# Residual, second layer norm and FFN of an AdaLN transformer block kept channels-on-partitions

**Profiler page.** One profiled execution on the slowest core, in us unless ns is written; L12 is line 12 of the kernel. 1 busy time (PEld: TensorE's weight loads), 2 busy tenths in 40 slices (PEclk: granted clock), 3 DMA queues, 4 the chain that ended last, 5 costly groups with the idle time before them and its releaser, 6 DMA issues.

```text
span 1032.8 us, 13028 instructions
## 1 busy us (share of the span) xinstructions
PE 1007.9 (98%) x5213; PEld 830.4 (80%) x5213; DVE 659.0 (64%) x830; ACT 312.8 (30%) x468; POOL 235.5 (23%) x181
## 2 busy tenths in 40 slices
PE   4999999999999999999999999999999999999996
PEld 3867678889888888889898788888888888888885
DVE  5966767598543685543858557866686687477622
ACT  2424334132431322422253423413441433143300
POOL 0000000423202122020312033343333323232411
PEclk9999999999999999999999999999999999999998
DMA  9997764765104353033344146646562755464321
GB/s 365 404 332 287 262 229 145 282 233 191 49 8 165 114 204 122 1 117 129 142 156 140 47 153 234 229 145 222 190 213 92 249 171 183 137 228 154 113 79 65
DMA packets 54428, 180.23 MB, mean 175 GB/s; under 512 B 5872, under 2 KB 6432, under 8 KB 54368
## 3 DMA queue, kind: packets, MB, share of 16 engines
q1 hardware_dynamic: 45152, 146.33, 41.4%
q0 software_dynamic: 9072, 33.03, 8.5%
q10 hardware_dynamic: 144, 0.03, 0.0%
HBM read 145.72 MB, written 33.64 MB: 174 GB/s over the span
## 4 chain that ended last, share of the span: by engine, by line
PE 95%; DMA 2%; DVE 1%; SPq 1%; ACT 0%; issue 0%; DVEq 0%; ACTq 0%
PE pairA L1420 8%; PE pairA L1421 8%; PE pairA L1422 8%; PE pairD L1420 7%; PE pairD L1421 7%; PE pairD L1422 7%; PE pairC L1420 7%; PE pairC L1421 7%; PE pairC L1422 7%; PE pairB L1420 6%; PE pairB L1422 6%; PE pairB L1421 6%; DMA w_raw<-in_wqkv 2%; PE pairB L1625 1%; PE pairB L1552 1%; PE pairC L1465 1%
## 5 line engine op out<-in xcount | busy, mean ns | idle before, releaser
L956 POOL TENSOR_TENSOR res<-res,row_bc 128x1024 f32<-128x1024 f32 x32 | 83.7, 2627 | 87.7 <-DMA res<-x_dram 79.0
L943 POOL TENSOR_TENSOR xr<-xr,row_bc 128x1024 f32<-128x1024 f32 x32 | 81.4, 2551 | 90.4 <-DMA xr<-in_x 89.9
L1420 PE MATMUL pairD<-w_hi,h_hi 128*128 128x256 f32 (+1 forms) x256 | 87.0, 340 | 0.0
L1421 PE MATMUL pairD<-w_lo,h_hi 128*128 128x256 f32 (+1 forms) x256 | 86.6, 338 | 0.0
L1422 PE MATMUL pairD<-w_hi,h_lo 128*128 128x256 f32 (+1 forms) x256 | 86.3, 337 | 0.0
L948 POOL DMA_DIRECT2D x_dram<-xr x32 | 18.2, 568 | 259.2 <-DVE xr L1326 259.2
L1117 ACT ACTIVATE w_hi<-w_sum 128x1024 fp32r<-128x1024 f32 x32 | 33.9, 1059 | 118.9 <-DVE w_sum L1370 118.6
L1421 PE MATMUL pairA<-w_lo,h_hi 128*128 128x256 f32 (+1 forms) x192 | 65.0, 338 | 0.0
L1420 PE MATMUL pairA<-w_hi,h_hi 128*128 128x256 f32 (+1 forms) x192 | 64.8, 338 | 0.0
L1422 PE MATMUL pairA<-w_hi,h_lo 128*128 128x256 f32 (+1 forms) x192 | 64.8, 337 | 0.0
L1420 PE MATMUL pairC<-w_hi,h_hi 128*128 128x512 f32 x160 | 63.1, 394 | 0.0
(11 more groups left out here) (358 smaller groups left out, 2551.9 us busy)
## 6 DMA issues: line engine op xcount, KB each, us to landing
wm<-in_wmod SPq DMA_DIRECT2D x40, 512.0 KB, 5.6
xr<-in_x SPq DMA_DIRECT2D x34, 512.0 KB, 3.9
z_cols<-in_x_cols SPq DMA_DIRECT2D x32, 512.0 KB, 6.1
x_dram<-xr POOLq DMA_DIRECT2D x32, 512.0 KB, 3.2
xs<-x_dram SPq DMA_DIRECT2D x32, 512.0 KB, 4.4
w2t<-in_w2t SPq DMA_DIRECT2D x32, 512.0 KB, 4.4
res<-x_dram SPq DMA_DIRECT2D x32, 512.0 KB, 6.4
out_y<-res POOLq DMA_DIRECT2D x31, 512.0 KB, 3.2
```

The lines of the kernel that those rows point to most:

```text
L943: nc.gpsimd.tensor_tensor(xt, xt, row_bc[:, :], ALU.add).then_inc(residual_made, 1)
L956: nc.gpsimd.tensor_tensor(rt, rt, row, ALU.add).then_inc(residual2_made, 1)
L1420: nc.tensor.matmul(out, left[0], right[0], start=first, stop=False, skip_group_check=True)
L1421: nc.tensor.matmul(out, left[0], right[1], start=False, stop=False, skip_group_check=True)
```

**Starting point.**

| | before |
|---|---|
| time, median of 3 | 1035.38 us (1035.36 to 1035.47) |
| profiled execution, span | 1032.8 us |
| PE (TensorE) busy | 1007.9 us, 98% |
| PEld (weight loads, beside PE) | 830.4 us, 80% |
| DVE (VectorE) busy | 659.0 us, 64% |
| ACT (ScalarE) busy | 312.8 us, 30% |
| POOL (GpSimd) busy | 235.5 us, 23% |
| share of the ending chain on PE | 95% |

**Reference program.**

```python
mod = (_silu(L0_c) @ L0_wmod).reshape(B, 6, 1, -1)
sa, ca, ga, sb, cb, gb = (mod[:, k] for k in range(6))
ga = (2 * (ga >= 0) - 1) * jnp.maximum(jnp.abs(ga), 0.25)      # gb likewise
h = _layernorm(x) * (1 + ca) + sa
q, k, v = split(h @ Wqkv + bqkv)
attn = softmax(q @ k.T / sqrt(256)) @ v
x = x + ga * (attn @ Wo + bo)                                   # x1, the residual
h = _layernorm(x) * (1 + cb) + sb                               # LN2
x = x + gb * (h @ weight.T + bias + (h @ A[i].T) @ Bw[i].T)     # FFN
```

**Patch.** x1, LN2's tiles and the output keep channels on partitions (`x1_dram` and `out_y` become [sequence, half, 128, 8, 512]; the host turns the output back). 512 tokens are one chunk, eight in all.

- O swaps its operands (the weight `wo` stationary, attention's output moving), with as many matmuls of the same size. The softmax's 1/sum no longer fits behind O, so ScalarE applies it to the probabilities (PN) ahead of their transposes. The gate `ga` is now a per-partition scalar, so `wo` is loaded and split once and not four times; bqkv's part for V goes into OH and OL.
- LN2: T is gone, with the row transposes RT and the steps TWM and TWT. Sums over channels: an add over the 8 channel tiles (R1: on GpSimd for chunks 0 and 1, one `tensor_reduce` on VectorE for the others), a split into high and low, then two matmuls against a matrix of 1/1024 (SM). Centring Z2 (GpSimd for chunks 0 and 1, else VectorE), squares on ScalarE (SQ), their addition on VectorE (SA2), two more matmuls (SV), rstd by Ln and Exp on ScalarE (RT2), scaling (ZN), scale and shift (AF), split (HI2, LO2).
- FFN: F swaps its operands, with as many matmuls. Gate and bias are one ScalarE step (FE), the residual is added on GpSimd (FP); for the last half tiles one VectorE operation (FL) stands in for two.
- GpSimd's `xr + row` becomes PB, of the same size; between PB of batch 3 lie R1 and Z2 of chunks 0 and 1. All lists of steps are new.

```diff
-                elif what == "T":
-                    n, half = i
-                    pe.wait_ge(x_normed, 2 * n + 2)
-                    for cc in range(4):
-                        for k in range(2):
-                            ct = 4 * half + cc
-                            last = nc.tensor.transpose(ps[:, (2 * cc + k) * P:(2 * cc + k + 1) * P],
-                                                       xs[:, k, ct * P:(ct + 1) * P], ident)
-                    last.then_inc(h_turned, 1)
+                elif what in ("SM", "SV"):
+                    n = i[0]
+                    pe.wait_ge(sum_lo_made, 2 * n + 1 + (what == "SV"))
+                    nc.tensor.matmul(ps[:, 0:CHUNK], mean_of[:, :], s_hi[:, :], start=True, stop=False)
+                    nc.tensor.matmul(ps[:, 0:CHUNK], mean_of[:, :], s_lo[:, :], start=False, stop=True).then_inc(sum_spread, 1)
...
                     for ct in range(4 * (s % 2), 4 * (s % 2) + 4):
                         last = product3(ps[:, t * BANK:(t + 1) * BANK],
-                                        both(h_hi[j], h_lo[j], ct, slice((2 * p + t) * P, (2 * p + t + 1) * P)),
-                                        both(w2_hi[h], w2_lo[h], ct, slice(None)), ct == 0, ct == CT - 1)
+                                        both(w2_hi[h], w2_lo[h], ct, slice((2 * p + t) * P, (2 * p + t + 1) * P)),
+                                        both(h_hi[n % 2], h_lo[x_slot(n)], ct, slice(None)), ct == 0, ct == CT - 1)
...
+        def sum_ready(eng, n):
+            eng.wait_ge(ld_x1[x_slot(n)], 16 * (n // 3 + 1))
+            if n == 0:
+                eng.wait_ge(k_done, 4 * B)
+                eng.wait_ge(q_done, 4 * B)
+                eng.wait_ge(v_done, 4 * B)
+            else:
+                eng.wait_ge(sum_lo_made, 2 * n)
...
+                elif what == "R1":            # GpSimd, chunks 0 and 1
+                    n = i[0]
+                    sum_ready(pool, n)
+                    zt = z_cols[x_slot(n)]
+                    for ct in range(1, CT):
+                        if ct > 1:
+                            pool.wait_ge(partly_summed, (CT - 2) * R1_POOL.index(n) + ct - 1)
+                        nc.gpsimd.tensor_tensor(s_sum[:, :], zt[:, 0, :] if ct == 1 else s_sum[:, :], zt[:, ct, :],
+                                                ALU.add).then_inc(sum_made if ct == CT - 1 else partly_summed, 1)
...
+                elif what == "PN":            # ScalarE
+                    b, t = i
+                    act.wait_ge(r_total_made, QT * b + t + 1)
+                    act.wait_ge(exp_made, QT * b + t + 1)
+                    nc.scalar.activation(probs[:, t % 2, :], probs[:, t % 2, :], ACT.Copy,
+                                         scale=r_total[:, t:t + 1]).then_inc(prob_made, 1)
...
+                elif what == "RT2":           # ScalarE
+                    nc.scalar.activation(spread2[:, :], ps[:, 0:CHUNK], ACT.Ln, bias=eps[:, 0:1]).then_inc(log_made, 1)
+                    act.wait_ge(log_made, n + 1)
+                    nc.scalar.activation(spread2[:, :], spread2[:, :], ACT.Exp, scale=-0.5).then_inc(rstd2_made, 1)
...
+                elif what == "R1":            # VectorE, the other chunks
+                    n = i[0]
+                    sum_ready(dve, n)
+                    nc.vector.tensor_reduce(s_sum[:, :], z_cols[x_slot(n)][:, :, :].rearrange("p c n -> p n c"), AX_X,
+                                            ALU.add).then_inc(sum_made, 1)
...
+POOL_ORDER = [
...
+    ("X1S", 2, 1), ("PB", 2, 2), ("PB", 2, 3), ("X1S", 2, 2), ("PB", 2, 4), ("X1S", 2, 3), ("X1S", 2, 4),
+    ("PB", 2, 5), ("X1S", 2, 5), ("PB", 2, 6), ("PB", 2, 7), ("X1S", 2, 6), ("X1S", 2, 7), ("PB", 3, 0), ("PB", 3, 1),
+    ("R1", 0), ("Z2", 0, 0), ("Z2", 0, 1), ("Z2", 0, 2), ("Z2", 0, 3), ("R1", 1), ("X1S", 3, 0), ("X1S", 3, 1),
+    ("PB", 3, 2), ("PB", 3, 3), ("X1S", 3, 2), ("X1S", 3, 3), ("Z2", 1, 0), ("Z2", 1, 1), ("PB", 3, 4), ("Z2", 1, 2),
+    ("Z2", 1, 3), ("X1S", 3, 4), ("PB", 3, 5), ("X1S", 3, 5), ("PB", 3, 6), ("PB", 3, 7), ("X1S", 3, 6),
```

More of the change, by code:

```diff
@@ L30 @@
 ROWS = 4
+RES = 4
+R1_POOL = (0, 1)
 GA_ROW, BO_ROW, GB_ROW, BIAS_ROW = range(ROWS)
@@ L36 @@
 LAST = B - 1
+PE_ORDER = [
[133 rows of a table added]
+]
+ACT_ORDER = [
[104 rows of a table added]
+]
+DVE_ORDER = [
[114 rows of a table added]
+]
+SP_ORDER = [
+    ("LN", 0, 0), ("LN", 0, 1), ("LN", 0, 2), ("LN", 0, 3), ("Lid",), ("Lwm", 0, 0), ("Lwm", 0, 1), ("LT", 0, 0, 0),
+    ("LWq", 1, 0), ("LT", 0, 0, 1), ("Lwm", 0, 2), ("Lwm", 0, 3), ("LWq", 2, 0), ("LT", 0, 0, 2), ("Lwm", 0, 4),
+    ("Lwm", 0, 5), ("LWq", 1, 1), ("LT", 0, 0, 3), ("Lwm", 0, 6), ("Lwm", 0, 7), ("LWq", 2, 1), ("LN", 0, 4),
+    ("LN", 0, 5), ("LN", 0, 6), ("LN", 0, 7), ("LT", 0, 1, 0), ("LT", 0, 1, 1), ("LT", 0, 1, 2), ("LT", 0, 1, 3),
+    ("LWq", 0, 0), ("LWq", 0, 1), ("Lwm", 1, 0), ("Lwm", 1, 1), ("Lwm", 1, 2), ("Lwm", 1, 3), ("LN", 1, 0),
+    ("Lwm", 1, 4), ("Lwm", 1, 5), ("Lwm", 1, 6), ("Lwm", 1, 7), ("LN", 1, 1), ("Lwm", 2, 0), ("Lwm", 2, 1),
+    ("Lwm", 2, 2), ("Lwm", 2, 3), ("LN", 1, 2), ("LT", 1, 0, 0), ("LT", 1, 0, 1), ("LT", 1, 0, 2), ("LT", 1, 0, 3),
+    ("Lwm", 2, 4), ("Lwm", 2, 5), ("LN", 1, 3), ("Lwm", 2, 6), ("Lwm", 2, 7), ("LN", 1, 4), ("Lwm", 3, 0),
+    ("Lwm", 3, 1), ("SW", 1, 0), ("Lwm", 3, 2), ("Lwm", 3, 3), ("LN", 1, 5), ("LBC", 1, 0), ("Lwm", 3, 4),
+    ("Lwm", 3, 5), ("Lwm", 3, 6), ("Lwm", 3, 7), ("LN", 1, 6), ("Lwm", 4, 0), ("Lwm", 4, 1), ("LN", 1, 7),
+    ("Lwm", 4, 2), ("Lwm", 4, 3), ("LN", 2, 0), ("Lwm", 4, 4), ("Lwm", 4, 5), ("LW",), ("SW", 1, 1), ("Lwm", 4, 6),
+    ("Lwm", 4, 7), ("LN", 2, 1), ("LBC", 1, 1), ("Lwm", 5, 0), ("Lwm", 5, 1), ("Lwm", 5, 2), ("Lwm", 5, 3),
+    ("LN", 2, 2), ("Lwm", 5, 4), ("Lwm", 5, 5), ("Lwm", 5, 6), ("Lwm", 5, 7), ("LN", 2, 3), ("LN", 2, 4),
[11 rows of a table added]
+    ("LRES", 0, 0, 0, 0), ("LRES", 0, 0, 0, 1), ("LRES", 0, 1, 0, 0), ("LRES", 0, 1, 0, 1), ("LW2", 0, 6),
[8 rows of a table added]
+    ("LRES", 3, 0, 0, 1), ("LW2", 3, 5), ("LRES", 3, 1, 0, 0), ("LRES", 3, 1, 0, 1), ("LW2", 3, 6),
+    ("LRES", 3, 0, 1, 0), ("LW2", 3, 7), ("LRES", 3, 0, 1, 1), ("LRES", 3, 1, 1, 0), ("LRES", 3, 1, 1, 1),
+]
+POOL_ORDER = [
[24 rows of a table added]
+]
 def host_constants():
@@ L527, in build_block @@
             wo_lo = sb("wo_lo", [P, DT, H], F32R, at=first)
+            mod_rows = sb("mod_rows", [P, H], at=first)
             probs = sb("probs", [P, 2, S], at=first)
-            row_bc = sb("row_bc", [P, H], at=first)
-            mod_rows = row_bc
             xr = sb("xr", [P, 2, H], at=first)
@@ L545, in build_block @@
         wm = [wm_pair[i // 2][:, i % 2, :] for i in range(8)]
-        wo_raw = [xr, probs, probs, probs]
+        wo_raw = xr
         rows_at = [xs[:, 0, :], probs[:, 0, :], probs[:, 1, :], xr[:, 0, :], xr[:, 1, :]]
+        with ExitStack() as early:
+            z_cols.append(sb("z2_cols", [P, CT, CHUNK], at=early))
+        h_lo.append(sb("h2_lo", [P, CT, CHUNK], F32R))
         w2t = sb("w2t", [P, 2, 2 * BANK])
-        w_sum = sb("w_sum", [P, 2, 2 * BANK])
-        a_stack = sb("a_stack", [P, H], F32R)
-        b_stack = sb("b_stack", [P, H], F32R)
-        a_used = sb("a_used", [P, H], F32R)
-        b_used = sb("b_used", [P, H], F32R)
-        pick = sb("pick", [P, 2, P])
-        pick_b = sb("pick_b", [P, 2, P], F32R)
         with ExitStack() as early:
@@ L560, in build_block @@
             b_raw = sb("b_raw", [P, H], at=early)
-        gate_bc = sb("gate_bc", [P, H])
-        row2_bc = sb("row2_bc", [P, H])
-        res = sb("res", [P, 4, 2 * BANK])
-        second_half = [sb("w2_hi1", [P, CT, BANK], F32R), sb("w2_lo1", [P, CT, BANK], F32R)]
-        gated = sb("gated", [P, 2 * BANK])
-        sb("spacer", [P, 6 * 256])
-        w2_hi = [sb("w2_hi0", [P, CT, BANK], F32R), second_half[0]]
-        w2_lo = [sb("w2_lo0", [P, CT, BANK], F32R), second_half[1]]
+        a_used = sb("a_used", [P, H], F32R)
+        b_used = sb("b_used", [P, H], F32R)
+        a_stack = sb("a_stack", [P, H], F32R)
+        b_stack = sb("b_stack", [P, H], F32R)
+        pick = sb("pick", [P, 2, P])
+        pick_b = sb("pick_b", [P, 2, P], F32R)
+        s_sum = sb("s_sum", [P, CHUNK])
+        with ExitStack() as early:
+            square = sb("square", [P, 2, CHUNK], at=early)
+        s_hi = sb("s_hi", [P, CHUNK], F32R)
+        s_lo = sb("s_lo", [P, CHUNK], F32R)
+        w2_lo1 = sb("w2_lo1", [P, CT, BANK], F32R)
+        spread2 = sb("spread2", [P, CHUNK])
+        mean_of = sb("mean_of", [P, P], F32R)
+        sb("unused", [P, H - CHUNK - P])
+        res = sb("res", [P, RES, 2 * CHUNK])
+        w2_hi1 = sb("w2_hi1", [P, CT, BANK], F32R)
+        w2_hi = [sb("w2_hi0", [P, CT, BANK], F32R), w2_hi1]
+        w2_lo = [sb("w2_lo0", [P, CT, BANK], F32R), w2_lo1]
+        gated = xs
         ld_const = sem("ld_const")
@@ L582, in build_block @@
         ld_wo = sem("ld_wo")
-        ld_row = sem("ld_row")
-        ld_gate2 = sem("ld_gate2")
```

(305 more changed lines are left out.)

306 lines of the change are left out of this document (42 added, 264 removed), and 750 rows, old and new, of tables (ACT_ORDER, DVE_ORDER, PE_ORDER, POOL_ORDER).

**Forecast.** TensorE was taken to bound the kernel, at full clock. Savings of 27.8, 2.1 and 0.7 us less 7.3 us added gave 23.3 us off, 1012 us; with 5 us of new waits, 1017 us, range 1010 to 1028.

**After the run.** New time over old: 1.0285, so slower.

| | before | after |
|---|---|---|
| time, median | 1035.43 us (1035.36 to 1035.96) | 1064.67 us (1063.2 to 1067.6) |
| ratio | | 1.0285, 95% interval 1.0268 to 1.0302 |
| profiled execution, span | 1032.8 us | 1062.0 us |
| PE busy | 1007.9 us | 999.7 us |
| DVE busy | 659.0 us | 668.8 us |

What follows compares the result with a forecast made beforehand.

Steps and rivals of the forecast that it cites:

- The sum on TensorE, 23.3 us off: Whole kernel: transposes 27.8 us and small instructions 2.1 us removed, matmuls 7.3 us added, tail 0.7 us shorter; 1012 us.
- The other engines have room: Around attention to FFN: VectorE and ScalarE busy 68 and 40 us of 100; VectorE loses about what it gains.
- the weak place: End of batch 3's attention: GpSimd's R1 (9 us) and Z2 (10 us) delay PB(3,4), X1, first W and F steps.
- 5 us of new waits: New TensorE waits allowed for at the end of batch 3's attention and elsewhere, 5 us in total.
- The way it could end slower: Eight chunks' LN2 chains each reach F some 3.5 us late: 28 us of waits, 1040 us; slower at 0.03.
- off the bound: ScalarE takes the gating, squares and PN without adding to the time, as TensorE bounds the kernel; no size given.

**Why the prediction was wrong.**

The main cause of the measured 29 us: LayerNorm 2 was made a long serial chain of VectorE, ScalarE and GpSimd steps, of which VectorE's sums over channels (six tensor_reduce of 7.5 us) and GpSimd's centring of the first two chunks (8 operations of 2.7 us, with VectorE held up beside them) are long enough that TensorE comes to its next step before its data. TensorE waited 38 us more than before, and working at the lower clock behind those waits lost it 10 us; that outweighs the 21 us saved on TensorE. With LN2's statistics and normalisation cut to an eighth of their columns, and every step and wait kept, the kernel took 1019.3 us instead of 1064.7 us. With only those two cut short, the sums reading one channel tile of eight and the centring 64 of 512 columns, it took 1033.2 us.

- **The sum on TensorE, 23.3 us off: right but for 2 us.** With LN2's statistics and normalisation cut to an eighth the kernel took 15.2 us less than the one before, though it waited 6 us more: 21 us saved. The removed transposes and the swapped operands of O and F did what was forecast.
- **"The other engines have room": wrong, and this step failed.** It was argued from busy shares: VectorE at 68 of 100 us and about as much gained as lost. The total was right (659 us before, 669 us after), but it says nothing of when a chunk's data are ready. From 600 to 700 us VectorE came to 92 of 100 us; and inside the FFN, where it was busy 76 to 81 of 100 us, TensorE still waited, since what counted was the time from a chunk's load to its last low part. That load has to wait for a slot of three; behind it stand R1 at 7.5 us, and R1 of the next chunk at 7.5 us ahead of this chunk's scaling. The prediction priced no term of that chain inside the FFN. With R1 of chunks 2 to 7 reading one tile of eight, the kernel took 1047.0 us, 17.7 us less, and the two waits on `h_lo` (the low parts that F reads, for chunks 3 and 5) fell from 4.8 and 5.7 us to 1.6 us each.
- **The step from attention to FFN named as the weak place: right place, wrong mechanism, and too small.** The prediction had GpSimd's addition PB(3,4), which prepares `xr`, come late behind the centring of chunk 1 and hold up X1, VectorE's step that empties the projection's PSUM pair into `xr`; and chunk 1's own F come late. In the trace PB(3,4) ended at 630.0 us and its X1 began at 639.5 us: VectorE itself was late, with two low parts at 6.24 us beside GpSimd's centring instead of some 2.4 us, two operations on 128 columns at 4.10 us and, ahead of the earlier wait before O, a cast of four elements at 2.38 us. With the centring cut to 64 columns the cast took 0.16 us, the wait for X1 (before a LoRA product for the FFN's weight) fell from 7.8 to 1.8 us, and the kernel took 1053.9 us. With the centring moved to VectorE, complete, it took 1059.0 us. No F of chunk 1 waited for its low parts; those of chunks 3 and 5 did.
- **5 us of new waits: the term that was mis-sized.** It was 38 us of waits. With the sums reading one tile of eight and GpSimd's centring cut to 64 columns, both at once, 17 us of waits were left, and the kernel took 1033.2 us.
- **The clock was not in the sum at all.** Before it was at 0.997 in the mean and 1.00 from 100 to 1020 us, so no price was set for losing it. In each of the four longest waits (4.4 to 7.8 us) it fell to the lower level, at which a matmul of 512 columns advances by 0.43 us and not 0.23 us; 10 us in all. With those same two cuts together the mean clock of the profiled run was back at 0.996.
- **The way it could end slower was seen, and dismissed.** 3.5 us late for each of eight chunks, 1040 us, was given a chance of 0.03. The profile before could not show which way the chain would fall; with a serial chain of more than ten steps over four engines put before TensorE, and only their busy time looked at, that chance was far too small.
- **ScalarE** got 139 us of new work, among it 16 table loads of 1.28 us. It was off the bound as said, so far as the loads go: without them the kernel took 1061.9 us, 2.7 us less, which is hardly clear of the noise.

GpSimd's hold on VectorE is what the Trainium skill describes in "SBUF — State Buffer", section "Who interferes with whom": a VectorE instruction with two SBUF inputs contends with a GpSimd instruction that reads SBUF, and a cast can as well, while one with at most one SBUF input outside the two-port modes does not. The trace agrees: the low parts, with two SBUF inputs, took 6.24 us for two, while reductions from PSUM stayed at 1.22 us beside GpSimd's centring.

Not settled: how much of the cost of VectorE's sums is their length in the chain and how much their load on VectorE, since the cut took both away; how much of the 10.8 us of GpSimd's centring is its own length and how much its hold on VectorE; and which steps make up the 17 us of waits that are left with both cuts. GpSimd's residual addition holds up VectorE inside the FFN too (two scalings took 4.5 us beside it, one alone 1.22 us), and no run took that away. Nor did a run change the order alone, with the next chunk's sum put behind this chunk's scaling.
